# A shared pool of PSUM banks, weights prepared in other places, and the maximum pass of an attention for two heads at a time

## The chip, the core and the metric

The kernel runs on one core of one Trainium2 chip. The core has five engines that each run their own list of instructions in order and wait for each other by semaphores: PE multiplies matrices, DVE (VectorE), ACT (ScalarE) and POOL (GpSimd) work on vectors, SP issues most DMAs. The metric is the time of one execution in microseconds.

## What is computed

32 sequences of 128 channels by 512 positions go through a gated cross-attention with 8 heads of 64 and then through a FFN whose activations are rounded to 8 bits and whose weights are ternary. Shortened from the reference:

```python
x = x + tanh(g_xattn) * xattn(layernorm(x), ctx)
x = x + tanh(g_ffn) * ffn(layernorm(x))

# xattn, for each sequence
q = Wq @ x;  k, v = split(Wkv @ ctx);  heads of 64 rows
out = softmax(q^T k) v
return Wout @ out + bout

# ffn: each of the three products is
xq = act_quant(fwht(x))          # Hadamard transform, then 8 bits by the row's maximum
wq = clip(round(w / mean(abs(w))), -1, 1) * mean(abs(w))
# gate and up: 512 -> 2048;  down(silu(gate) * up): 2048 -> 512
```

## The kernel before

**An iteration.** One list, PLACE, gives every step a position in ticks. An iteration has 32 ticks, one for each block of scores (8 heads by 4 blocks of 128 keys). `run` adds an engine's lag to the positions, takes them modulo 32 and writes each engine's steps in that order; a step with a negative position works for a later sequence, one past 32 for an earlier one. So the list of one iteration holds three phases of different sequences side by side: A (names with a_) projects q, k and v of the next ones, finds the row maxima of the scores and spreads the heads by DMA; B (b_) computes scores, exponentials and the product with v; C (c_) is the FFN of an earlier one. 36 iterations are written, the outer ones in part. An engine never takes a later step first.

**Phase A.** A projection (`a_proj`) is three matmuls of 512 columns into one PSUM bank, since operands are split into an upper and a lower f16 half. ACT copies the upper half out of the bank (L730), DVE subtracts it and writes the lower half (L545), which frees the bank. `a_heads` on SP then issues 12 DMAs that put the halves of two heads into q1, k1 (upper q over upper q, upper k over lower k, 128 rows) and q2, k2. `a_max` takes a block of 128 queries of one head, multiplies q1 with k1 into a bank (L846), and DVE takes the maximum of each row (L552). There are 32 of these in an iteration. When the eight of two heads are done, `a_row` transposes them on PE (L853) and `a_maxrow` sends them to a row of q2 by DMA. The score matmuls (L866, L867) then come out with the maximum subtracted. The first scores of two heads wait for their 12 DMAs and for that row.

**PSUM.** The eight banks have fixed owners: psA (two banks) serves projections, maxima and `a_row`, in an order found by a small plan; psS (two) the scores; psO (one) the product with v; psX (one) the transposes of O, the output projection and the start of C; psC (two), in turn, gate, up and the rest of C. A matmul waits until the last user of its bank has been read.

**Phase C in short.** For each of four parts, gate and up are four matmuls each (L941); ACT takes tanh, DVE multiplies (L627, L635). `c_fly` is 14 butterflies on DVE (L647) over hb, `c_hT` and `c_had2` finish the Hadamard transform on PE, then come the rounding (L667), transposes and `c_down` (L992).

**Weights.** The three FFN weights are made ternary once, in pieces of 128x2048. For each matrix ACT sums absolute values of four pieces (L701), PE and DVE make the mean of that, and DVE rounds each piece in two passes (L514, L515): below minus half the mean, and above half of it less that. The steps of W_STEPS are spread evenly over the two iterations before and at the first scores.

## Time and profile before

| | us |
|---|---|
| median of three runs | 2544.77 (2543.12 to 2546.93) |
| the profiled execution | 2544.98 |
| its span, first to last instruction | 2543.1 |
| PE busy | 2247.9 (88%) |
| DVE busy | 2026.0 (80%) |
| ACT busy | 1695.2 (67%) |
| POOL busy | 1487.6 (58%) |

The span is what the trace covers; the profiled execution's own time is 1.9 us more. The end of a matmul in the trace is modelled: matmuls that follow each other start 0.2 us apart and are shown 0.38 us long, so what a matmul costs is read from start to start. The granted clock of PE has a mean of 0.942 over the span, where 1.00 is 2.4 GHz and 0.50 is 1.2 GHz.

### The profile page before, as it was taken

How to read it: one execution, taken by the hardware profiler on the slowest of the kernel's cores; microseconds unless marked ns; L12 is line 12 of the kernel's file. 1: busy time of each engine (PE TensorE's matmuls, PEld its weight loads, DVE VectorE, ACT ScalarE, POOL GpSimd, SP SyncE). 2: the span in 40 equal slices, each digit the busy share in tenths (PEclk: the TensorE clock that was granted, in tenths of full speed). 3: DMA queues.
4: the chain of work that ended last, by engine and by line, in shares of the span. 5: the costliest groups of instructions: out<-in, count | busy, mean ns of one | idle time of the engine just before them, and what ended most of it. 6: DMA issues, size and time to landing. Idle time of an engine off the chain costs nothing.

```text
span 2543.1 us, 57948 instructions
## 1 busy us (share of the span) xinstructions
PE 2247.9 (88%) x21510; PEld 1335.5 (53%) x21510; DVE 2026.0 (80%) x3822; ACT 1695.2 (67%) x2589; POOL 1487.6 (58%) x1382
## 2 busy tenths in 40 slices
PE   3668999999999989999999999998999999899986
PEld 0335555555555655555555555565555555555553
DVE  6778888788888778888878888877888887888865
ACT  2657767766766766776776676676677677667661
POOL 0566656665666566565666566656656566656560
PEclk7779999999999999999999999999999999999998
DMA  6421212112122221221211212222122121121200
...
DMA packets 144646, 146.81 MB, mean 58 GB/s; under 512 B 28912, under 2 KB 127984, under 8 KB 143088
## 3 DMA queue, kind: packets, MB, share of 16 engines
...
## 4 chain that ended last, share of the span: by engine, by line
PE 59%; DVE 17%; issue 11%; POOL 10%; ACT 2%; DMA 0%; SPq 0%; DVEq 0%; POOLq 0%; ACTq 0%
POOL P_hl L466 7%; PE psA L846 7%; DVE neg_max L552 5%; PE psS L867 5%; PE psC L941 5%; PE psS L866 5%; PE psC L969 5%; PE psC L992 5%; PE psX L903 4%; PE psO L882 4%; PE psO L884 3%; PE psO L883 3%; PE psA L791 3%; DVE hb L647 3%; PE psA L792 2%
## 5 line engine op out<-in xcount | busy, mean ns | idle before, releaser
L466 POOL TENSOR_TENSOR P_hl<-P,P_hl 128x512 f16<-128x512 f32 x1024 | 1227.0, 1222 | 594.8 <-ACT P_hl L746 594.0
L552 DVE TENSOR_REDUCE neg_max<-psA 128x1 f16<-128x512 f32 x1024 | 696.8, 687 | 312.4 <-PE psA L846 311.0
L739 ACT ACTIVATE P<-psS 128x512 f32<-128x512 f32 x1024 | 612.3, 598 | 400.1 <-PE psS L867 365.8
L746 ACT CAST P_hl<-P 128x1024 f16<-128x1024 f32 x512 | 536.1, 1047 | 31.4 <-ACT P L739 0.4
L846 PE MATMUL psA<-k,q 128*128 128x512 f16 x1024 | 409.3, 400 | 162.3 <-DVE neg_max L552 85.2
L882 PE MATMUL psO<-v_hi,P_hl 128*128 128x65 f16 x4096 | 442.7, 197 | 39.5 <-DVE O L574 25.7
L882 PEld LDWEIGHTS psO<-v_hi,P_hl 128*128 128x128 f16 x4096 | 387.2, 100 | 126.2 <-DVE O L574 85.7
L884 PE MATMUL psO<-v_hi,P_hl 128*128 128x65 f16 x4096 | 442.3, 197 | 0.0
L883 PE MATMUL psO<-v_lo,P_hl 128*128 128x64 f16 x4096 | 441.9, 196 | 0.0
L867 PE MATMUL psS<-q,k 65*128 65x512 f16 x1024 | 407.4, 398 | 0.0
L883 PEld LDWEIGHTS psO<-v_lo,P_hl 128*128 128x128 f16 x4096 | 385.6, 100 | 41.0 <-issue 1.9
L866 PE MATMUL psS<-q,k 128*128 128x512 f16 x1024 | 404.6, 395 | 1.0 <-DVE ws L522 1.0
L647 DVE TENSOR_TENSOR hb<-hb 128x512 f32<-128x512 f32 (+1 forms) x448 | 386.4, 886 | 1.4
L884 PEld LDWEIGHTS psO<-v_hi,P_hl 128*128 128x128 f16 x4096 | 385.4, 100 | 0.0
L846 PEld LDWEIGHTS psA<-k,q 128*128 128x128 f16 x1024 | 102.4, 100 | 300.6 <-DVE neg_max L552 129.1
L730 ACT CAST qk<-psA 128x512 f16<-128x512 f32 x256 | 149.8, 585 | 135.1 <-PE psA L793 128.2
L545 DVE TENSOR_TENSOR qk<-psA,qk 128x512 f16<-128x512 f32 x256 | 174.0, 680 | 10.4 <-ACT qk L730 10.4
L867 PEld LDWEIGHTS psS<-q,k 65*128 65x128 f16 x1024 | 103.4, 101 | 121.4 <-issue 17.4
L730 ACT CAST v_hi<-psA 128x512 f16<-128x512 f32 x128 | 75.3, 588 | 131.4 <-PE psA L793 130.5
L969 PE MATMUL psC<-had,hT 128*128 128x128 f32 x1024 | 140.8, 281 | 0.5 <-ACT hb L779 0.5
L969 PEld LDWEIGHTS psC<-had,hT 128*128 128x128 f32 x1024 | 130.1, 193 | 9.9 <-ACT hb L779 0.9
L941 PE MATMUL psC<-wg_t,xqT 128*128 128x512 fp8e4 x512 | 132.4, 381 | 2.4 <-DVE th L627 1.8
...
## 6 DMA issues: line engine op xcount, KB each, us to landing
...
```

What stands on the lines that cost most here:

```text
L466: G.tensor_tensor(P_hl[:, h % 2, 1, 2 * pr + k, :], P[:, c % 2, k * N:k * N + N], P_hl[:, h % 2, 0, 2 * pr + k, :], ALU.subtract).then_inc ...
L552: V.tensor_reduce(neg_max[:, i // NT, i % NT:i % NT + 1], a_bank("a_max", i), AX.X, ALU.max, negate=True).then_inc(max_taken, 1)
L647: V.tensor_tensor(o[:, :, sign, :], a[:, :, 0, :], a[:, :, 1, :], ALU.subtract if sign else ALU.add).then_inc(fly_v, 1)
L739: S.activation(P[:, c % 2, (jt % 2) * N:(jt % 2 + 1) * N], psS[:, u % 2, :], ACT.Exp).then_inc(p_done, 1)
L746: S.copy(P_hl[:, h % 2, 0, 2 * pr:2 * pr + 2, :], P[:, c % 2, :].rearrange("p (t i) -> p t i", t=2)).then_inc(p_hi, 1)
L846: mm(a_bank("a_max", i), q1[:, h, 128 * it:128 * it + 128], k1[:, h, :], start=True, stop=True).then_inc(max_filled, 1)
L866: mm(psS[:, use % 2, :], k1[:, h, keys], q1[:, h, :], start=True, stop=False)
L867: mm(psS[:, use % 2, :], k2[:, h, keys], q2[:, h, :], start=False, stop=True).then_inc(s_filled, 1)
L882: mm(out, hi, v_hi[:, par, jt, h, :], start=jt == 0 and it == 0, stop=False, skip_group_check=True)
L883: mm(out[:, 0:D], hi, v_lo[:, par, jt, h, :], start=False, stop=False, skip_group_check=True)
L884: last = mm(out, lo, v_hi[:, par, jt, h, :], start=False, stop=jt == NT - 1 and it == NT - 1, skip_group_check=True)
L969: last = mm(out[:, 128 * b:128 * b + 128], hT[:, 512 * q + 128 * b:512 * q + 128 * b + 128], had32[:], start=True, stop=True)
```

## The change

Three things change, in one diff.

**The maximum pass.** `a_max` now reads the upper halves straight from qk, where head 2j stands on partitions 0 to 63 and head 2j+1 on 64 to 127, and no longer the copies in q1 and k1. It issues two matmuls one after the other, each on 64 rows of the array, into two neighbouring banks; the lower half of k is left out of this product, which gives only the number to subtract. DVE reduces both banks in one instruction. There are 16 steps in place of 32, one every two ticks. They wait for ACT's copy of q and not for DMAs; the scores now wait for the DMAs of q1 and k1 themselves, and the projection of k waits for the maxima that read the old one.

**The pool.** psA, psX and psC become five banks of one pool. A plan (HOLD, STARTS, BANK) goes through all iterations in order of position and gives each use the bank, or pair of banks, that is free first by estimated holding times. `wait_for_bank` waits for the last user of each. Some positions and lags move with it.

**The weights.** They become steps of PLACE. ACT shifts each piece with a scale and a bias that rounds (`w_round`), DVE clamps it in place to one step on either side, and ACT takes the bias off and writes the ternary piece (`w_cast`). They begin eight ticks before the first scores and end 46 ticks after them.

```diff
-        psA = pb("psA", [128, 2, 512], F32)
+        POOLED = 5
+        ps = pb("ps", [128, POOLED, 512], F32)
         psS = pb("psS", [128, 2, 512], F32)
         psO = pb("psO", [128, 512], F32)
-        psX = pb("psX", [128, 512], F32)
-        psC = pb("psC", [128, 2, 512], F32)
...
-            for i in range(GROUP):
-                PLACE.append((8 * j - 17.2 + i, "a_max", GROUP * j + i))
+            for i in range(NT):
+                PLACE.append((8 * j - 17.2 + 2.0 * i, "a_max", NT * j + i))
...
-            PLACE.append(((53.8 + 0.45 * i if i < 6 else 59.2 + 0.12 * (i - 6) if i < 12 else 62.2 + 2.0 * (i - 12)), "c_fly", i))
+            PLACE.append(((53.8 + 0.45 * i if i < 6 else 59.2 + 0.42 * (i - 6) if i < 12 else 61.9 + 1.7 * (i - 12)), "c_fly", i))
...
+        PLACE += [(-40.0, "w_load", 0), (-40.0, "w_load", 1), (-40.0, "w_load", 2)]
+        for m in range(3):
+            w_at, i = -8.0 + 17.0 * m, 5 * m
+            for k in range(4):
+                PLACE.append((w_at + 1.3 * k, "w_abs", i + k))
+            PLACE += [(w_at + 2.0, "w_load", i + 3), (w_at + 6.4, "w_sum", m), (w_at + 7.2, "w_scale", m)]
+            for k in range(1, 5):
+                PLACE += [(w_at + 6.9 + 2.0 * k, "w_round", i + k), (w_at + 9.6 + 2.0 * k, "w_cast", i + k)]
...
+        WIDE = {"a_max": 2}
...
+        for t in range(-2, B + 3):
+            for pos, period, name, i in STARTS:
+                n = t - period
+                if 0 <= n < B and (n == 0 or name != "w_sum"):
+                    wide = WIDE.get(name, 1)
+                    ready = [max(free_at[b:b + wide]) for b in range(POOLED - wide + 1)]
+                    bank = ready.index(min(ready))
+                    own = range(bank, bank + wide)
+                    BANK[name, i, n] = bank
+                    USED_LAST[name, i, n] = [user[b] for b in own if user[b] is not None]
+                    for b in own:
+                        user[b] = (name, i, n)
+                        free_at[b] = max(ready[bank], TICKS * t + pos) + HOLD[name]
...
+            def w_round(n, par, i):
+                m = LOADS[i][0]
+                dve.wait_ge(raw_shifted, 4 * m + i % 5)
+                V.tensor_scalar(raw[i % 3], raw[i % 3], ROUND + 1.0, ROUND - 1.0, ALU.min, ALU.max).then_inc(raw_clamped, 1)
...
-                V.tensor_reduce(neg_max[:, i // NT, i % NT:i % NT + 1], a_bank("a_max", i), AX.X, ALU.max,
+                bank = BANK["a_max", i, n]
+                V.tensor_reduce(neg_max[:, 2 * j:2 * j + 2, it:it + 1], ps[:, bank:bank + 2, :], AX.X, ALU.max,
                                 negate=True).then_inc(max_taken, 1)
...
+                S.activation(raw[i % 3], raw[i % 3], ACT.Identity, bias=round32[:], scale=ws[:, 8 + m:9 + m]).then_inc(raw_shifted, 1)
...
+                S.activation(t, raw[i % 3], ACT.Copy, bias=-ROUND, saturate=False).then_inc(raw_rounded, 1)
...
+            def wait_for_bank(name, i, n):
+
+                for before in USED_LAST[name, i, n]:
+                    s, per, count = released(*before[0:2])
+                    at(pe, s, per, before[2], count)
+                    pe.sem_inc(pe_passed, 1)
...
+                    at(pe, proj_hi, J_USES, n, PROJ.index(("q", j)) + 1)
+                wait_for_bank("a_max", i, n)
+                for odd in range(2):
+                    own = slice(D * odd, D * odd + D)
+                    last = mm(ps[:, BANK["a_max", i, n] + odd, :], qk[own, 0, j, 128 * it:128 * it + 128], qk[own, 2, j, :],
+                              start=True, stop=True)
+                last.then_inc(max_filled, 1)
```

What this moves is shown at three places. On PE, late in an iteration, after the last part of gate and up, before (L791 to L793 is a projection, L846 a maximum, L866 and L867 the scores):

```order
L791 MATMUL psA<-c_hl,wqkv_hi 128x512
L792 MATMUL psA<-c_hl,wqkv_lo 128x512
L793 MATMUL psA<-c_hl,wqkv_hi 128x512
L846 MATMUL psA<-k,q 128x512
L866 MATMUL psS<-q,k 128x512
L867 MATMUL psS<-q,k 128x512
L791 MATMUL psA<-x_hl,wqkv_hi 128x512
L792 MATMUL psA<-x_hl,wqkv_lo 128x512
L793 MATMUL psA<-x_hl,wqkv_hi 128x512
L846 MATMUL psA<-k,q 128x512
L866 MATMUL psS<-q,k 128x512
L867 MATMUL psS<-q,k 128x512
```

and in the change, at the same place (L784 to L786 the projection, L836 the pair of maxima, L858 and L859 the scores):

```order
L858 MATMUL psS<-q,k 128x512
L859 MATMUL psS<-q,k 128x512
L784 MATMUL ps<-x_hl,wqkv_hi 128x512
L785 MATMUL ps<-x_hl,wqkv_lo 128x512
L786 MATMUL ps<-x_hl,wqkv_hi 128x512
L836 MATMUL ps<-qk 128x512 x2
L858 MATMUL psS<-q,k 128x512
L859 MATMUL psS<-q,k 128x512
```

A maximum stood ahead of each scores; now a pair stands behind the projection of q and the next scores have none.

On DVE at the same place, before (L538 is xn, L552 a maximum, L545 a lower half, L647 a butterfly):

```order
L538 TENSOR_SCALAR xn<-xt,a_mv,a_rs 128x512
L552 TENSOR_REDUCE neg_max<-psA 128x1 x2
L545 TENSOR_TENSOR qk<-psA,qk 128x512
L647 TENSOR_TENSOR hb<-hb 128x4x128 x2
L552 TENSOR_REDUCE neg_max<-psA 128x1
L647 TENSOR_TENSOR hb<-hb 128x2x256 x2
L647 TENSOR_TENSOR hb<-hb 128x512
L545 TENSOR_TENSOR qk<-psA,qk 128x512
L647 TENSOR_TENSOR hb<-hb 128x512
```

and in the change (L519, L535, L526 and L628 in the same order; L552 and L557 take a head's output from psO):

```order
L519 TENSOR_SCALAR xn<-xt,a_mv,a_rs 128x512
L535 TENSOR_REDUCE neg_max<-ps 128x2
L526 TENSOR_TENSOR qk<-ps,qk 128x512
L628 TENSOR_TENSOR hb<-hb 128x4x128
L526 TENSOR_TENSOR qk<-ps,qk 128x512
L628 TENSOR_TENSOR hb<-hb 128x4x128
L535 TENSOR_REDUCE neg_max<-ps 128x2
L628 TENSOR_TENSOR hb<-hb 128x2x256
L552 RECIPROCAL rsum<-psO 128x4
L557 TENSOR_TENSOR O<-psO,rsum 128x4x64
L628 TENSOR_TENSOR hb<-hb 128x2x256
L628 TENSOR_TENSOR hb<-hb 128x512 x2
```

The second lower half of k and q has moved from behind four butterflies to behind one, and the butterflies stand singly between other steps.

On DVE in the first iteration with scores, two pieces of a weight, before (L514 and L515 round it):

```order
L514 TENSOR_SCALAR th<-hb,ws 128x2048
L515 SCALAR_TENSOR_TENSOR wu_t<-hb,ws,th 128x2048
L552 TENSOR_REDUCE neg_max<-psA 128x1 x3
L560 TENSOR_SCALAR max_row<-psA 8x128
L514 TENSOR_SCALAR th<-hb,ws 128x2048
L515 SCALAR_TENSOR_TENSOR wu_t<-hb,ws,th 128x2048
L552 TENSOR_REDUCE neg_max<-psA 128x1
L545 TENSOR_TENSOR v_lo<-psA,v_hi 128x512
```

and on ACT in the change (L680 shifts, L686 writes the piece, L725 is an upper half, L734 an exponential, L741 its f16 copy):

```order
L680 ACTIVATE hT<-hT,round,ws 128x2048
L734 ACTIVATE P<-psS 128x512
L725 CAST qk<-ps 128x512
L686 ACTIVATE wg_t<-hb 128x2048
L734 ACTIVATE P<-psS 128x512
L741 CAST P_hl<-P 128x1024
L680 ACTIVATE hb<-hb,round,ws 128x2048
L734 ACTIVATE P<-psS 128x512
L686 ACTIVATE wg_t<-hT 128x2048
```

DVE's two passes have become two of ACT, between exponentials, and one clamp on DVE.

## Rows read from the trace of the kernel before

**Rows 1.** Stretches: length; busy (count) of PE, PEld, DVE, ACT, POOL; clock, DMA share, GB/s
```profile
0.00:71.60 71.60, 27.12 (x59) 6.33 (x60) 44.55 (x59) 23.71 (x33) 6.42 (x14) 0.68 0.60 203
71.60:165.60 94.00, 59.72 (x489) 30.76 (x487) 72.52 (x91) 54.38 (x78) 55.64 (x37) 0.77 0.35 108
165.60:234.60 69.00, 60.52 (x596) 34.25 (x597) 53.16 (x103) 47.73 (x72) 41.32 (x40) 0.95 0.18 47
983.90:1059.00 75.10, 69.22 (x677) 41.47 (x674) 61.14 (x119) 51.96 (x81) 46.05 (x44) 0.95 0.21 54
2473.20:2543.10 69.90, 45.87 (x295) 28.08 (x293) 34.95 (x69) 15.62 (x26) 5.83 (x8) 0.83 0.02 8
```

**Rows 2.** One iteration in two parts; then the maximum matmuls alone in the second
```profile
983.90:1038.20 54.30, 53.55 (x536) 33.32 (x533) 43.06 (x88) 39.29 (x62) 34.37 (x33) 1.00 0.23 61
1038.20:1059.00 20.80, 15.67 (x143) 8.15 (x142) 18.08 (x32) 12.66 (x20) 11.68 (x11) 0.84 0.15 37
1038.20:1059.00 20.80, 3.51 (x8) 0.76 (x8) 0.84 0.15 37
```

**Rows 3.** Timeline of PE there: start, us, instruction, idle before and its releaser
```profile
1044.01 0.39 PE L846 MATMUL psA<-k,q 128*128 128x512 f16 x1 [1.71 <-DVE neg_max L552]
1050.95 0.61 PE L846 MATMUL psA<-k,q 128*128 128x512 f16 x1 [2.54 <-DVE qk L545]
```

**Rows 4.** Timeline of DVE in the same stretch
```profile
1042.60 0.76 DVE L538 TENSOR_SCALAR xn<-xt,a_mv,a_rs 128x512 f32<-128x512 f32 x1
1043.28 0.68 DVE L552 TENSOR_REDUCE neg_max<-psA 128x1 f16<-128x512 f32 x1
1047.45 2.84 DVE L647 TENSOR_TENSOR hb<-hb 128x512 f32<-128x512 f32 x3
1050.21 0.68 DVE L545 TENSOR_TENSOR qk<-psA,qk 128x512 f16<-128x512 f32 x1
1052.32 1.28 DVE L552 TENSOR_REDUCE neg_max<-psA 128x1 f16<-128x512 f32 x2
```

**Rows 5.** A slice of 2.5 us just after these waits
```profile
1050.00:1052.50 2.50, 1.50 (x4) 0.33 (x5) 2.47 (x6) 0.06 (x1) 2.50 (x2) 0.50 0.00 0
```

**Rows 6.** Timeline of PE around a transpose of the maxima
```profile
1033.47 0.38 PE L867 MATMUL psS<-q,k 65*128 65x512 f16 x1
1033.69 1.03 PE L941 MATMUL psC<-wu_t,xqT 128*128 128x512 fp8e4 x4
1034.65 0.22 PE L853 MATMUL psA<-eye,neg_max 128*8 128x128 f16 x1
1034.80 0.66 PE L896 MATMUL psX<-eye,O 128*128 128x128 f32 x4
```

**Rows 7.** Groups by line and shape: busy us, mean ns, idle before them
```profile
L647 DVE TENSOR_TENSOR hb<-hb 128x512 f32<-128x512 f32 x384 | 292.7, 790 | 1.4
L647 DVE TENSOR_TENSOR hb<-hb 128x1024 f32<-128x1024 f32 x64 | 93.7, 1467 | 0.0
L514 DVE TENSOR_SCALAR th<-hb,ws 128x2048 bf16<-128x2048 f32 x8 | 11.3, 1413 | 0.0
L515 DVE SCALAR_TENSOR_TENSOR wu_t<-hb,ws,th 128x2048 fp8e4<-128x2048 f32 x3 | 8.6, 2866 | 0.1
L701 ACT ACTIVATE z<-hb 128x2048 f16<-128x2048 f32 x8 | 15.3, 1909 | 0.2 <-DMA hb<-in_w_gateT 0.2
L846 PEld LDWEIGHTS psA<-k,q 128*128 128x128 f16 x1024 | 102.4, 100 | 300.6 <-DVE neg_max L552 129.1
```

**Rows 8.** Timeline of SP's queue before the first score
```profile
22.80 1.19 SPq L391 DMA_DIRECT2D q<-qk  x2
30.52 1.16 SPq L391 DMA_DIRECT2D q<-qk  x2
57.80 0.76 SPq L400 DMA_DIRECT2D q<-max_row  x1
```

**Rows 9.** Timeline of PE after the last scores: a gate step
```profile
2507.34 1.02 PE L941 MATMUL psC<-wg_t,xqT 128*128 128x512 fp8e4 x4 [0.80 <-DVE th L627]
```

328 lines of the change are left out of this document (137 added, 191 removed).

## The prediction

> **What bounds the kernel now.** I began with the busy time by stage, from one start of an iteration's scores to the next. The span of 2543.1 us falls into 71.6 us before the first score, a first iteration of 94.0, a second of 69.0, thirty that fill 2238.6 us (74.6 each) and an end of 69.9 [rows 1]. So 88% of the time is one repeated iteration, and what the change does to that iteration decides.
>
> Such an iteration has two parts with different limits [rows 2]. In the first 54.3 us PE is busy 53.55 us at clock 1.00, DVE 43.06: PE is the bound. In the last 20.8 us PE is busy only 15.67 us, DVE 18.08, and the mean clock is 0.84: DVE is the bound. The second part is where gate, up and the butterflies of the FFN meet the projections and the maxima of the next element. PE's rows show it [rows 3]: a maximum tile waits 1.71 us for a reduction, another 2.54 us for a lower half, and takes 0.61 us in place of the usual 0.38 itself. DVE's rows say why [rows 4]: the reduction at 1043.28 stands behind xn, the lower half at 1050.21 behind 2.84 us of butterflies, and psA has just two banks, so PE, in order, can't go round them. The waiting also costs clock: after it, from 1050.0, the granted clock is 0.50, the 1.2 GHz level of the two [rows 5]. Two estimates from these rows: PE idles 20.8 - 15.67 = 5.1 us, and as a modelled end reaches 0.16 us past the next start (below), some seven stops make it 6.3 us of waiting. A mean clock of 0.84 is 2 x 0.16 x 20.8 = 6.7 us at the lower level; PE busy for three quarters of that would have done its 5.0 us in half, so 2.5 us go there.
>
> **The maximum pass on PE.** Before, two tiles of 512 columns cost two pitches. The pitch is 0.217 us: four L941 take 1.03, the last of them 0.38 from start to end, so three pitches are 0.65 [rows 6]. That is 0.43 us for two heads. After, two matmuls of 64 rows each stand side by side. Their price isn't in this trace. The nearest row is the transpose of the maxima, L853, the only matmul with another shape of tile (128*8 against 128*128) [rows 6]. The fifth pitch after 1033.69 would fall at 1034.56; L853 starts at 1034.65, so 0.09 us are lost going in. It holds PE until 1034.80, 0.15 us for 128 columns that at this pitch are 0.05, so 0.10 are lost coming out. I take that 0.19 for each visit to the halves, since each of the 16 pairs stands alone between full matmuls. If the two run together, a pair is 0.22 + 0.19 = 0.41 us: nothing is won on PE. If one runs after the other it is 0.43 + 0.19 = 0.62. Upper bound: each side drained to the modelled end of a matmul (0.38 - 0.22 = 0.16) and then a weight load that nothing hides (0.100 [rows 7]), so 0.43 + 2 x 0.26 = 0.95. Lower bound: no loss, 0.22. I take 0.41.
> The Trainium skill, "TensorEngine Tiling (Array Packing)", Key Properties, says that a change of tiling mode drains TensorE; the trace's 0.09 and 0.10 around L853 agree with it. Read alone, its promise that different tiles run in parallel would give 0.22 a pair, and over the 12 pairs in PE's part 12 x 0.19 = 2.3 us an iteration more gain than I count.
>
> **The read over two banks.** Two reductions in a row take 1.28 us, one is 0.68, so their pitch is 0.60 [rows 4]. For a read of 1024 the nearest pair of shapes is L647: 790 ns for 512 and 1467 for 1024, a ratio of 1.86 [rows 7]. 0.68 x 1.86 is 1.27 us alone, some 1.18 in a row, against 1.20 for two. I count 0.0 to 0.1 us a pair, at most 1.6 us an iteration, and 0.5 us in DVE's part (4 of 16 pairs: 8 of some 32 maxima lie there [rows 2]). The price: a reduction holds DVE 1.2 us at once, and both banks stay taken for that long.
>
> **The pool.** It takes nothing off an engine. It lets a projection stand in a bank that gate or up has left, and the new numbers put the two lower halves of k and q between the butterflies instead of behind them (the order of DVE shows it). But successive pairs are handed the same two banks, so a pair still waits for the reduction before it, two ticks back. DVE's work in that part, 18.08 us less 0.5, remains the floor; it can trail PE by about half a tick more than before (the second hT stands later and the last butterflies earlier), some 1.2 us. So the 20.8 us become at best 16.4, and 17.2 if a third of the half clock stays: I take 17.2, a gain of 3.6 us. Ends: 0 (no relief) and 6.3 (all the waiting gone). The first part stays at 54.3, since 12 x (0.41 - 0.43) is nil and PE has no waiting to lose there. The new semaphore increments ahead of the pool's matmuls ride on PE's sequencer; c_gate and c_up had the like before, with no loss between them (the four L941 start 0.22 after L867 [rows 6]).
>
> **The weights.** DVE's two passes over 12 pieces (1413 and 2866 ns in the rows [rows 7], some 51 us in all) become one clamp each, some 17 us by the first of these rows. ACT gets 24 passes more over 128x2048; by L701's 1909 ns [rows 7] that is 46 us. And they move: none but the first four sums now stands ahead of the first score. Before, SP issued the loads of the first heads from 22.80 and of the second from 30.52, 7.7 us apart, but the row of maxima, behind the third, left only at 57.80 [rows 8]: the third waited for projections that waited for DVE. Back to back the three end at 22.8 + 3 x 7.7 = 46, with x and ctx at 47; the row and its landing make 50. First score: 50 instead of 71.6, ends 46 and 62. The first iteration is then ACT's: 54.4 busy [rows 1] less 12.5 for its six sums is 41.9, plus 16 passes of 1.91 and eight sums of 2.1 gives 89; I take 88 for 94.0. The second gets 8 passes on ACT, 47.7 + 15.3 = 63 of 69 [rows 1], bunched behind the exponentials: 74, ends 69 and 80. At the end, gate's waits for a bank (0.80 [rows 9], three of them) go: 68 for 69.9.
>
> **Sum.** 50 + 88 + 74 + 30 x (74.6 - 3.6 = 71.0) + 68 = 2410. The profiled execution took 2544.98 us, 1.9 more than its span, and the median of the runs is 2544.77, the same. So 2412 us.
>
> **Rivals.** (a) The pool takes all the waiting and the clock stays up: 6.3 an iteration in place of 3.6, 30 x 2.7 = 81 less, 2331. For it: DVE has 11 us free in the first part [rows 2], into which its backlog could slide. Against it: the same pair of banks comes back, and the first hT waits for the butterflies. (b) The halves run one after the other: 0.62 a pair, 12 x 0.21 x 30 = 76 more, 2488. No row here speaks on it but that every matmul before follows the last by its full pitch. (c) The change doesn't do what it says: PE still stops behind each reduction, now of 1.2 us, and the 20.8 stay. 280 for the rest + 30 x 74.4 + 2 = 2514. For it: the reuse of two banks. (d) Slower: going to the halves and back drains PE in full and the halves run in turn, 0.95 a pair. Then 0.54 x 12 x 30 = 194 more, 2606; past 0.78 us a pair (133 us over 360 pairs is 0.37 on 0.41) the kernel is slower than before. Against it: the 0.19 around L853.
> The Trainium skill's drain, in the page above, is the mechanism of (d); by that rule alone, with no figure for it, (d) can't be excluded.
>
> **How the numbers follow.** My forecast, 2412 with its own range from 2360 to 2455, has 45%; (a) 18%, (b) 15%, (c) 12%, (d) 10%. The range is from 2318, which takes in (a) but for its deepest part, to 2518, which takes in (b) and (c) and leaves out (d). A measurement of this kernel tells apart about 0.2%. Faster by more: 0.87, all but (d) and a little of (c); within: 0.03; slower: 0.10.
>
> **What would show it.** Right: pairs start 0.40 to 0.45 us ahead of the next full matmul; the wide reduction reads 1.2 to 1.3 us; an iteration of 71 us with its last part near 17; first score near 50; ACT busy near nine tenths in the first iteration. Wrong: two starts of a pair 0.2 us apart (b), over 0.3 us lost at each side (d), waits of 2 us for a reduction still there (c), no half clock in steady state (a), or a first score at 60 or later, because something else than SP's order held it.

## The result, and the profile after

The changed kernel takes 2565.74 us (median of five, 2559.04 to 2571.53), the kernel before in the same comparison 2544.77 (2542.01 to 2548.46). The ratio is 1.008, with a 95% interval from 1.0059 to 1.0101: slower by 0.8%, where 2412 us had been forecast. The profiled execution has a span of 2564.0 us, 20.9 more than before.

The busy time by stage, the answer to [rows 1]: columns as there, and the fourth line is again one iteration in the steady state.

```profile
0.00:55.24 55.24, 18.77 (x60) 5.80 (x60) 28.12 (x42) 18.73 (x28) 5.09 (x13) 0.80 0.56 173
55.24:151.93 96.69, 60.95 (x488) 28.78 (x486) 42.17 (x61) 86.32 (x98) 38.19 (x36) 0.71 0.45 141
151.93:231.24 79.31, 65.97 (x599) 34.88 (x598) 60.13 (x96) 62.48 (x82) 47.59 (x43) 0.87 0.22 59
991.53:1067.93 76.40, 67.66 (x673) 39.41 (x672) 61.79 (x103) 51.26 (x82) 47.11 (x44) 0.98 0.21 54
2495.10:2564.00 68.90, 44.86 (x294) 29.84 (x292) 37.78 (x71) 16.31 (x27) 9.33 (x10) 0.81 0.02 8
```

The third iteration starts at 231.2 us, 4 us earlier than before (235.0 by the same mark, the second matmul of its first score tile); the forecast had it 23 earlier. The thirty that followed fill 2263.9 us, 75.5 each by the prediction's division, against 74.6 and the 71.0 forecast: 134 of the 154 us that the sum missed. That division counts the last element only up to its last score. From start to start over 29 whole iterations the numbers are 74.98 before and 76.04 after; these are used from here on.

The same iteration cut where [rows 2] cut it, at the 25th of its 32 score tiles; the third line holds the maximum matmuls alone.

```profile
991.53:1048.15 56.62, 53.24 (x531) 31.68 (x530) 42.19 (x77) 38.53 (x62) 33.37 (x32) 1.00 0.22 57
1048.15:1067.93 19.78, 14.41 (x143) 7.73 (x142) 19.60 (x27) 12.72 (x21) 13.74 (x12) 0.91 0.19 44
1048.15:1067.93 19.78, 1.57 (x8) 0.47 (x8) 0.91 0.19 44
```

The part that was DVE's is 1.0 us shorter, and DVE now works in 19.60 of its 19.78 us, where it had 18.08 of 20.80. The part that was PE's is 2.3 us longer here (2.1 in the mean), although PE is busy 0.3 us less in it: it now waits where it did not.

PE's timeline around a pair of maxima (start, length, instruction, count), the answer to [rows 6]; then two waits of the last part, to set beside [rows 3], and one of the first part.

```profile
1034.83 1.03 PE L928 MATMUL ps<-wu_t,xqT 128*128 128x512 fp8e4 x4
1035.79 0.39 PE L836 MATMUL ps<-qk 64*128 64x512 f16 x2
1036.11 0.39 PE L858 MATMUL psS<-q,k 128*128 128x512 f16 x1
...
1055.00 0.39 PE L836 MATMUL ps<-qk 64*128 64x512 f16 x2 [2.04 <-DVE neg_max L535]
1058.88 0.39 PE L836 MATMUL ps<-qk 64*128 64x512 f16 x2 [1.78 <-DVE neg_max L535]
...
1030.73 0.39 PE L836 MATMUL ps<-qk 64*128 64x512 f16 x2 [0.88 <-DVE neg_max L535]
```

The two matmuls of a pair end within the length of one, 0.39 us: they run side by side (over all 512 pairs the two starts lie 0.004 us apart). Four pitches of 0.217 after 1034.83 a next full matmul would start, at 1035.70, so going in costs 0.09; from the pair to the next full matmul it is 0.32, which is a pitch of 0.22 and 0.10 coming out. The three waits are all for the reduction of the pair before.

### The profile page after: what moved, and what is told of

The parts are those of the page before. It is cut to its first block, busy times and chain, and to the rows that moved or that the text cites. A ratio compares the mean times of both kernels' runs of the same rounds, so it can differ in the third digit from the quotient of the medians.

```text
span 2564.0 us, 59003 instructions
## 1 busy us (share of the span) xinstructions
PE 2221.0 (87%) x21510; PEld 1279.6 (50%) x21510; DVE 1990.0 (78%) x3296; ACT 1696.9 (66%) x2613; POOL 1506.3 (59%) x1382
## 4 chain that ended last, share of the span: by engine, by line
PE 57%; DVE 28%; issue 10%; ACT 2%; SPq 2%; DMA 1%; POOL 0%; DVEq 0%; POOLq 0%; ACTq 0%
DVE hb L628 11%; DVE neg_max L535 7%; PE ps L928 6%; PE psS L858 6%; PE psS L859 5%; PE ps L956 5%; PE ps L894 5%; PE ps L976 4%; PE ps L836 4%; PE ps L784 3%; PE psO L874 3%; PE psO L876 3%; PE psO L875 3%; PE ps L785 2%; PE ps L786 2%
## 5 line engine op out<-in xcount | busy, mean ns | idle before, releaser
L734 ACT ACTIVATE P<-psS 128x512 f32<-128x512 f32 x1024 | 612.3, 599 | 401.2 <-PE psS L859 396.4
L535 DVE TENSOR_REDUCE neg_max<-ps 128x2 f16<-128x1024 f32 x512 | 622.7, 1217 | 8.8 <-PE ps L836 8.6
L741 ACT CAST P_hl<-P 128x1024 f16<-128x1024 f32 x512 | 535.3, 1045 | 36.9 <-ACT P L734 0.4
L858 PE MATMUL psS<-q,k 128*128 128x512 f16 x1024 | 408.4, 399 | 32.8 <-ACT P L734 32.8
L628 DVE TENSOR_TENSOR hb<-hb 128x512 f32<-128x512 f32 (+1 forms) x448 | 416.1, 947 | 1.4
L859 PE MATMUL psS<-q,k 65*128 65x512 f16 x1024 | 408.2, 399 | 0.0
L836 PE MATMUL ps<-qk 64*128 64x512 f16 x1024 | 207.1, 398 | 168.8 <-DVE neg_max L535 152.8
L725 ACT CAST qk<-ps 128x512 f16<-128x512 f32 x256 | 149.5, 584 | 231.3 <-PE ps L786 231.2
L526 DVE TENSOR_TENSOR qk<-ps,qk 128x512 f16<-128x512 f32 x256 | 175.6, 686 | 70.7 <-ACT qk L725 64.3
L836 PEld LDWEIGHTS ps<-qk 64*128 64x128 f16 x1024 | 54.5, 93 | 324.3 <-issue 312.5
L634 DVE TENSOR_REDUCE cs<-hb 128x1 f32<-128x512 f32 x128 | 87.8, 686 | 127.2 <-ACT hb L772 124.5
L858 PEld LDWEIGHTS psS<-q,k 128*128 128x128 f16 x1024 | 101.8, 99 | 162.8 <-issue 69.5
L609 DVE SCALAR_TENSOR_TENSOR th<-th,ps 128x512 f32<-128x512 f32 x128 | 87.6, 685 | 73.0 <-ACT th L762 73.0
L748 ACT COPY OT<-ps 128x512 f32<-128x512 f32 x128 | 75.5, 590 | 101.4 <-PE ps L886 101.4
L956 PE MATMUL ps<-had,hT 128*128 128x128 f32 x1024 | 140.8, 281 | 0.0
```

The source lines that it names most:

```text
L535: V.tensor_reduce(neg_max[:, 2 * j:2 * j + 2, it:it + 1], ps[:, bank:bank + 2, :], AX.X, ALU.max, negate=True).then_inc(max_taken, 1)
L628: V.tensor_tensor(o[:, :, sign, :], a[:, :, 0, :], a[:, :, 1, :], ALU.subtract if sign else ALU.add).then_inc(fly_v, 1)
L734: S.activation(P[:, c % 2, (jt % 2) * N:(jt % 2 + 1) * N], psS[:, u % 2, :], ACT.Exp).then_inc(p_done, 1)
L741: S.copy(P_hl[:, h % 2, 0, 2 * pr:2 * pr + 2, :], P[:, c % 2, :].rearrange("p (t i) -> p t i", t=2)).then_inc(p_hi, 1)
L836: last = mm(ps[:, BANK["a_max", i, n] + odd, :], qk[own, 0, j, 128 * it:128 * it + 128], qk[own, 2, j, :], start=True, stop=True)
L858: mm(psS[:, use % 2, :], k1[:, h, keys], q1[:, h, :], start=True, stop=False)
```

## The experiments

Each kernel below was timed beside the kernel before; the ratio is to that. The first four columns come from the traces: where the third iteration starts, and the means over 29 steady iterations of the first 24 and the last 8 score tiles ("ticks") and of the whole. The two steady columns say which of the two parts an edit touched.

| kernel | third starts | first 24 | last 8 | iteration | median us | ratio, 95% interval |
|---|---|---|---|---|---|---|
| before | 235.0 | 54.28 | 20.70 | 74.98 | 2544.8 | 1 |
| changed | 231.2 | 56.35 | 19.69 | 76.04 | 2565.7 | 1.008 (1.0059 to 1.0101) |
| e1 weights only | 229.4 | 54.27 | 20.63 | 74.90 | 2541.1 | 0.9983 (0.9975 to 0.9992) |
| e2 single maxima | 224.9 | 54.26 | 19.66 | 73.91 | 2496.8 | 0.9811 (0.9798 to 0.9824) |
| e3 full array | 230.3 | 56.54 | 19.71 | 76.25 | 2571.6 | 1.0105 (1.0091 to 1.0119) |
| e4 two reads | 230.9 | 56.71 | 20.38 | 77.10 | 2599.5 | 1.0215 (1.0201 to 1.0229) |
| e5 other banks | 230.7 | 60.14 | 22.30 | 82.44 | 2756.4 | 1.0831 (1.0810 to 1.0851) |
| e6 free pair | 230.6 | 55.15 | 19.41 | 74.56 | 2518.2 | 0.9898 (0.9883 to 0.9913) |
| e7 pool, old places | 227.9 | 53.95 | 21.16 | 75.11 | 2537.5 | 0.9976 (0.9966 to 0.9985) |
| e8 earlier O | 230.4 | 54.68 | 23.44 | 78.12 | 2624.9 | 1.0313 (1.0295 to 1.0330) |
| e9 later FFN, single | 217.0 | 63.64 | 16.95 | 80.59 | 2689.7 | 1.0572 (1.0556 to 1.0588) |
| e10 later FFN, pairs | 227.7 | 64.51 | 17.10 | 81.62 | 2730.7 | 1.0724 (1.0699 to 1.0749) |
| e11 light POOL, pairs | 226.6 | 56.56 | 16.80 | 73.36 | 2478.7 | 0.9744 (0.9730 to 0.9759) |
| e12 light POOL, single | 222.0 | 54.18 | 18.53 | 72.72 | 2457.0 | 0.9659 (0.9643 to 0.9676) |
| e13 places, no pool | 239.8 | 61.45 | 23.75 | 85.20 | 2844.6 | 1.1176 (1.1156 to 1.1196) |
| e14 old projections | 224.7 | 54.11 | 20.89 | 75.00 | 2529.4 | 0.9941 (0.9925 to 0.9956) |
| e15 old butterflies | 226.7 | 54.72 | 20.73 | 75.45 | 2545.7 | 1.0002 (0.9993 to 1.0012) |
| e16 load first | 223.0 | 54.27 | 19.66 | 73.92 | 2494.3 | 0.9802 (0.9787 to 0.9818) |
| e17 split moved, single | 223.4 | 54.28 | 18.89 | 73.17 | 2473.9 | 0.9725 (0.9705 to 0.9746) |
| e18 split moved, pairs | 231.7 | 56.47 | 19.46 | 75.94 | 2560.2 | 1.0063 (1.0042 to 1.0083) |

### The change taken apart: e1, e2, e7, e13

e1 puts the spread weights alone into the kernel before.

```diff
-                V.scalar_tensor_tensor(t, raw[i % 3], ws[:, 4 + m:5 + m], w_below, ALU.is_gt,
-                                       ALU.subtract, saturate=False).then_inc(raw_rounded, 1)
+                V.tensor_scalar(raw[i % 3], raw[i % 3], ROUND + 1.0, ROUND - 1.0, ALU.min, ALU.max).then_inc(raw_clamped, 1)
...
+                PLACE += [(w_at + 6.9 + 2.0 * k, "w_round", i + k), (w_at + 9.6 + 2.0 * k, "w_cast", i + k)]
```

> The kernel before with the change's spread weights and nothing else: its two fixed sets of banks, its single maxima and its places stay. In the changed kernel the time up to the third iteration fell from 234.6 to 231.2 us, and each of the thirty iterations rose from 74.6 to 75.5. Theory T (the stretch before the steady state and the steady state are two separate matters, and the weights touch the first alone): first score near 55, up to the third iteration 228 to 234, steady 74.6 unchanged, so 2538 to 2545 us. Rival P (the pool and the pairs lengthen the first two iterations as they do the others, and the weights alone would give what was predicted for them): up to the third iteration 212 to 220, so 2522 to 2530 us.

2541.1 us, a steady iteration of 74.90, the third at 229.4. Theory T holds, but for the first score, which came at 58.1 us and not near 55: the weights touch the first stretch alone, and give 4 us.

e2 is the changed kernel with the maximum pass as before: one head, one bank, one read, one tick. With it go back its lag on DVE (0.55 tick for 0.95) and the time for which the plan holds its bank.

```diff
-        WIDE = {"a_max": 2}
+        WIDE = {}
...
-                    last = mm(ps[:, BANK["a_max", i, n] + odd, :], qk[own, 0, j, 128 * it:128 * it + 128], qk[own, 2, j, :],
-                              start=True, stop=True)
+                mm(bank_of("a_max", i, n), q1[:, h, 128 * it:128 * it + 128], k1[:, h, :], start=True,
+                   stop=True).then_inc(max_filled, 1)
```

> The changed kernel with the maximum pass as it was: one head at a time over the full array, one bank each, one step a tick, read bank by bank. The pool, the weights and the moved places stay. Theory T (what the pool was to give is lost because successive pairs stand in the same two banks, so PE can be only one reduction ahead of DVE): single maxima in five banks have two or three to run ahead into, so an iteration falls to 72 to 74, total 2450 to 2515 us. Rival M (the moved places and lags make the new stops, whatever the maxima are): an iteration of 75 or more, 2550 to 2580 us. Rival S (the prediction's term for the pool was right, and the pair costs more than its 0.41 us): 71, near 2430 us.

2496.8 us, 1.9% faster than before. So the change holds a gain of 44 us (pool and places, e1 to e2) and a loss of 69 us (the pairs, e2 to the changed kernel). One iteration of e2, cut as above:

```profile
964.33:1018.59 54.26, 53.42 (x532) 33.28 (x530) 43.01 (x88) 39.45 (x63) 32.67 (x32) 1.00 0.23 60
1018.59:1038.21 19.62, 14.46 (x144) 8.49 (x143) 18.91 (x32) 11.66 (x19) 12.98 (x12) 0.83 0.17 40
```

The first part is back at 54.26, the last is where the pairs had it. So the pairs' price lies in the first 24 ticks. PE's longest sum of waits over the whole run in the changed kernel (what waits, for whom; us, times, longest):

```profile
PE ps L836 <- DVE neg_max L535: 152.8, 107, 5.9
```

The same view of e2, where L831 is the maximum:

```profile
PE psO L868 <- DVE O L555: 146.1, 32, 4.8
PE ps L831 <- DVE neg_max L533: 6.9, 32, 0.7
```

With single maxima the waits for reductions ahead of a maximum go, and in their place one wait an iteration, of 4.6 us, stands ahead of the product with v.

e7 keeps e2's pool and returns every step but the weights' to the old places and lags; e13 is the reverse, the new places with the old fixed banks.

```diff
-            PLACE += [(8 * j - 31.15, "a_proj", ("k", j)), (8 * j - 29.95, "a_proj", ("q", j)),
+            PLACE += [(8 * j - 30.45, "a_proj", ("k", j)), (8 * j - 29.25, "a_proj", ("q", j)),
...
-            PLACE.append(((53.8 + 0.45 * i if i < 6 else 59.2 + 0.42 * (i - 6) if i < 12 else 61.9 + 1.7 * (i - 12)), "c_fly", i))
+            PLACE.append(((53.8 + 0.45 * i if i < 6 else 59.2 + 0.12 * (i - 6) if i < 12 else 62.2 + 2.0 * (i - 12)), "c_fly", i))
```

> The kernel with pool, spread weights and single maxima (2496.8 us), with the places and lags of the kernel before for everything but the weights. Theory Q (the pool gives the 44 us by itself): 2485 to 2510 us. Rival O (the moved lower halves and butterflies give them, with the pool only making room): 2525 to 2550 us, near the 2541.1 of the spread weights alone.

> The kernel before with the spread weights (2541.1 us) and the change's places and lags, but with its own fixed banks and single maxima, so without the pool. Pool with old places gave 2537.5 us, pool with new places 2496.8. Theory T (the pool and the places give only together: the projections can be ahead of the butterflies only where a bank is free for them): 2530 to 2570 us. Rival O (the order of DVE gives it all, the pool nothing): 2490 to 2515 us.

2537.5 and 2844.6 us. Together with e1 (2541.1) and e2 (2496.8) this is a square: the pool is worth 4 us at the old places and 348 at the new ones. Neither gives the 44 us alone. At the old places the pool does not shorten an iteration at all (75.11 against e1's 74.90). In e13 PE waits 262.1 us, 161 times, to start a projection behind a reduction: there the places put projections where the two old banks are still taken.

### Which of the places: e14, e15

e14 returns only the projections to their old places (the first pair of lines above, and the lag of the lower halves from 1.4 to 1.0), e15 only the butterflies and the first transpose of the hidden state (the second pair).

> Pool, spread weights, single maxima (2496.8 us) with the projections and their lower halves back at the places and lag of the kernel before; butterflies and the rest stay at the new ones. The prediction had counted on these lower halves standing between the butterflies. If they give the gain of the places: an iteration of 74.7 to 75.2 in place of 73.9, 2520 to 2540 us. If the butterflies do: 2490 to 2508 us.

> Pool, spread weights, single maxima (2496.8 us) with the second half's butterflies and the first transpose of the hidden state back at the places of the kernel before (0.12 tick apart in place of 0.42); the projections stay at the new ones. If the spreading of the butterflies gives the gain of the places: 2520 to 2540 us. If the lower halves of the projections do: 2490 to 2508 us.

2529.4 and 2545.7 us: each of the two, undone by itself, loses the gain of an iteration (75.00 and 75.45 for 73.91), e15 by more than was expected. The lower halves between the butterflies, on which the prediction counted, are needed, but so are the butterflies further apart. (In the orders of DVE shown with the change, five butterflies stand ahead of the second lower half before, not four.) Each move also changes the banks that the plan hands out; no run separates that.

### What a pair costs: e3, e4, e5, e6

e3 gives each pair the whole array, one head after the other, and keeps the rest.

```diff
-                    last = mm(ps[:, BANK["a_max", i, n] + odd, :], qk[own, 0, j, 128 * it:128 * it + 128], qk[own, 2, j, :],
+                    last = mm(ps[:, BANK["a_max", i, n] + odd, :], q1[:, 2 * j + odd, 128 * it:128 * it + 128],
+                              k1[:, 2 * j + odd, :], start=True, stop=True)
```

> The changed kernel, each pair as two matmuls of 128 rows over the whole array instead of two in its halves (operands q1 and k1; the pool, the wide read and the places stay). Theory T (a pair costs 0.41 us with its two changes of shape, against 2 x 0.216 = 0.43): the same within 0.5%, 2555 to 2577 us. Rival S (changing shape costs more than shows at the starts, such as weight loads that no longer run ahead): faster by 1% or more, below 2540 us.

2571.6: 0.2% slower than the pair in the halves, which is within the noise (the two intervals overlap). These pairs also wait for the DMAs of q1 and k1 again. The halves are not where the time went; 0.41 against 0.43 us a pair is what the trace gives for the two.

e4 splits the wide read, both banks still released by the second half.

```diff
-                V.tensor_reduce(neg_max[:, 2 * j:2 * j + 2, it:it + 1], ps[:, bank:bank + 2, :], AX.X, ALU.max,
+                for odd in range(2):
+                    last = V.tensor_reduce(neg_max[:, 2 * j + odd, it:it + 1], ps[:, bank + odd, :], AX.X, ALU.max, negate=True)
+                last.then_inc(max_taken, 1)
```

> The changed kernel with the reduction over two banks split in two of 512 columns, both released by the second as now. 16 x (1.28 - 1.22) = 1.0 us more of DVE an iteration. Theory T (DVE's order sets when the banks come free, and DVE has slack in much of the iteration): some 0.2 to 0.7 us an iteration more, 2570 to 2590 us. Rival W (it is the wide read itself that holds PE up): no change or faster, 2565 us or below.

2599.5, an iteration 1.06 us longer, above the expected range. By the means over 29 iterations DVE is busy 0.69 us more in the last part, which grows by 0.69, and 0.61 more in the first, which grows by 0.36: DVE's added work is passed on in full where it is the bound, and by more than half even where it has gaps. The wide read itself is a help.

e5 changes the choice of banks alone.

```diff
                     bank = ready.index(min(ready))
+                    if wide == 2:
+                        other = [b for b in range(POOLED - 1) if all(user[k] is None or user[k][0] != "a_max" for k in (b, b + 1))]
+                        other = [b for b in other if ready[b] <= TICKS * t + pos + 0.9]
+                        bank = min(other, key=lambda b: ready[b]) if other else bank
```

> The changed kernel, where only the choice of banks differs: a pair takes two banks that the pair before did not use, if such a place is free within 0.9 tick of its time. By the table, 52 of 64 pairs stood in a bank of the pair before; now 17 of 64 do. The trace of the changed kernel has PE waiting 152.8 us for reductions ahead of a pair. Theory T (each pair is held by the reduction of the pair before it in the same banks): these waits fall by half or more, an iteration from 76.0 to 74 to 75.3, total 2505 to 2545 us. Rival N (five banks are too few for reads that take two at once, and what the pairs gain the projections and the FFN lose): the same or slower, 2555 to 2620 us.

2756.4 us, far beyond the rival's range. Half of theory T came: PE's waits for reductions ahead of a pair fell from 152.8 to 11.8 us. But all of its waits ahead of a pair together rose from 168 to 254 us, and the first part of an iteration by 3.8. A pair that does not follow the pair before has to wait for two neighbours that others hold, as PE's waits show:

```profile
PE ps L840 <- DVE neg_max L539: 11.8, 4, 6.8
PE ps L840 <- DVE th L613: 55.8, 26, 2.4
PE ps L840 <- ACT hT L771: 42.5, 44, 1.3
PE ps L840 <- DVE xqT L605: 25.8, 16, 1.6
```

So the return to the same two banks was the better of the two choices tried; no other was.

e6 lets the two heads of a pair run together into any two single banks, each with its own read and release.

```diff
-        WIDE = {"a_max": 2}
+        WIDE = {}
+        STARTS = [(pos, period, name, k) for pos, period, name, i in STARTS
+                  for k in ((2 * i, 2 * i + 1) if name == "a_max" else (i,))]
...
+                for odd in range(2):
+                    at(dve, max_filled, M_USES, n, 2 * i + odd + 1)
```

> The changed kernel; the two heads still run together in the halves of the array, but into any two single banks, each read by a reduction of 512 columns and freed by itself. The pool, the weights and the places stay. The kernel with single maxima and the same pool ran at 2496.8 us, the changed one at 2565.7. Theory T (what costs is that two neighbouring banks are taken together and freed together by one read): most of the 69 us come back, 2495 to 2525 us. Rival B (it is the bunching: two maxima at one point of PE's order every second tick, of which the second's read ends later): 2545 to 2600 us.

2518.2 us: 47 of the pairs' 69 us come back, though DVE has its two short reads again. PE still waits for both banks before it starts a pair, so what e6 undoes is that the two must be neighbours and that one read gives both back: most of the price is that. The other 21 us, with 0.9 us of the first part (55.15 against 54.26) in them, are not taken apart: what is left between e6 and e2 is the bunching into every second tick, the halves, the lag on DVE and the holding time.

### What fills the last eight ticks: e8 to e12

e2's one wait is for O, and DVE reaches O behind two butterflies. e8 moves that step of DVE ahead of them.

```diff
-            PLACE.append((4 * h + 8.3, "b_o", h))
+            PLACE.append((4 * h + (7.15 if h == 5 else 8.3), "b_o", h))
```

> The kernel with pool, spread weights and single maxima (2496.8 us); on DVE the sixth head's normalisation (the division by the sums, which empties the one bank of the weighted values) goes ahead of the second half's first butterflies instead of behind two or three of them. In that kernel's trace PE waits for it once an iteration, 4.8 us, 146.1 us in all, and has hardly another wait; DVE starts it 3.0 us after the lower half ahead of it ended. Theory T (with the banks relieved, this one wait is all that is left between PE and its work): the wait falls by about 3 us an iteration, 71 in place of 73.9, total 2400 to 2425 us. Rival D (DVE's backlog in that stretch is what counts, and a butterfly pushed back by 0.6 us makes PE wait later for the transposes of the hidden state): 2470 to 2500 us.

2624.9 us, worse than either expectation. DVE's timeline there in e2:

```profile
1027.23 3.11 DVE L626 TENSOR_TENSOR hb<-hb 128x512 f32<-128x512 f32 x2
1030.46 0.42 DVE L555 TENSOR_TENSOR O<-psO,rsum 128x256 f32<-128x256 f32 x1
1031.40 2.01 DVE L626 TENSOR_TENSOR hb<-hb 128x512 f32<-128x512 f32 x3
```

And in the same place of e8:

```profile
1150.60 0.42 DVE L555 TENSOR_TENSOR O<-psO,rsum 128x256 f32<-128x256 f32 x1
1152.73 3.12 DVE L626 TENSOR_TENSOR hb<-hb 128x512 f32<-128x512 f32 x2
1156.38 4.15 DVE L626 TENSOR_TENSOR hb<-hb 128x512 f32<-128x512 f32 x3
```

O is early and the wait for it gone, but PE then stops for the last maximum of the row, 8.7 us in this iteration, since that reduction stands behind six butterflies. And the same three butterflies take 4.15 us in place of 2.01. The wait had only changed its place, and DVE had become slower. POOL's timeline says beside what: in e2 it idles from 1029.8 to 1035.06, which covers the three, and in e8 it works beside all of them.

```profile
1035.06 2.27 POOL L446 TENSOR_TENSOR P_hl<-P,P_hl 128x512 f16<-128x512 f32 x2 [5.27 <-ACT P_hl L738]
...
1155.28 3.15 POOL L446 TENSOR_TENSOR P_hl<-P,P_hl 128x512 f16<-128x512 f32 x2
1158.39 1.59 POOL L414 TENSOR_TENSOR x_hl<-xn,x_hl 128x512 f16<-128x512 f32 x1
```

e9 and e10 let the second half's butterflies and all of the FFN behind them stand up to two ticks later, without and with pairs; e9 also moves a weight load (below).

```diff
-            PLACE.append(((53.8 + 0.45 * i if i < 6 else 59.2 + 0.42 * (i - 6) if i < 12 else 61.9 + 1.7 * (i - 12)), "c_fly", i))
+            PLACE.append(((53.8 + 0.45 * i if i < 6 else 59.2 + 0.75 * (i - 6) if i < 12 else 63.9 + 1.7 * (i - 12)), "c_fly", i))
```

> The kernel with pool, spread weights and single maxima (2496.8 us) with two edits in stages of their own. First, SP issues the fourth weight load ahead of the third projections' transfers instead of behind them. In the changed kernel ACT waits 12.1 us for that load and the first score, which stands on PE behind the matmul of the weights' sum, comes at 55. Theory L: it comes at 47 to 50. Rival: something else holds it, 54 or later. Second, the second half's butterflies and everything of the FFN behind them stand up to two ticks later. In the kernel with single maxima DVE is busy 9.1 of 9.2 us while PE waits 4.7 us for it once an iteration, and in the twelve ticks behind that place it idles 6 us. Theory T (that backlog is the bound, and it can slide): an iteration of 71 to 72.5 in place of 73.9. Rival D (the work meets other waits there): 73.5 or more. Total by L and T 2405 to 2455 us; by L alone 2480 to 2490.

> The changed kernel, its pairs kept, with the second half's butterflies and the FFN behind them up to two ticks later, as the one edit. Theory T (what holds the pairs' banks is DVE's backlog in that stretch): an iteration of 73 to 75 in place of 76.0, total 2475 to 2535 us. Rival N (two neighbouring banks for each pair are too many of five wherever DVE's work stands; a choice of banks that spared the pair before cost 7%): 2555 to 2640 us.

2689.7 and 2730.7 us. The last eight ticks do fall, to 16.95 and 17.10, but the first 24 grow by 9.4 and 8.2: what slid met other work, and every place that moves also makes the table hand out other banks. The theory that the backlog can slide for nothing fell. Theory L of e9 came close: the first score at 51.0 us, 1 us past its range, and the third iteration at 217.0 instead of e2's 224.9.

e11 (pairs) and e12 (single maxima) ask about the slow butterflies: POOL forms the lower halves of the weights of attention for 64 of 512 columns, and the rest is left out.

```diff
-                    G.tensor_tensor(P_hl[:, h % 2, 1, 2 * pr + k, :], P[:, c % 2, k * N:k * N + N],
-                                    P_hl[:, h % 2, 0, 2 * pr + k, :], ALU.subtract).then_inc(p_lo, 1)
+                    G.tensor_tensor(P_hl[:, h % 2, 1, 2 * pr + k, 0:64], P[:, c % 2, k * N:k * N + 64],
+                                    P_hl[:, h % 2, 0, 2 * pr + k, 0:64], ALU.subtract).then_inc(p_lo, 1)
```

> The changed kernel with a part left out: POOL forms the lower half of the weights of attention for 64 of 512 columns only (the rest stays zero), so POOL is nearly idle and its P_hl steps end sooner. In the changed kernel a butterfly of 512 columns takes DVE 0.68 us with POOL idle and up to 1.5 with POOL busy, 13.0 us an iteration against 12.1 before and 10.6 if all were alone. Theory C (this meeting is on the path: the moved butterflies meet POOL more, and the 0.9 us are most of what an iteration grew): butterflies near 10.8 us, an iteration of 73 to 74.5 in place of 76.0, 2475 to 2520 us. Rival N (the time is set by the pairs' banks, and DVE's 2 us more are off the path): 75.3 or more, 2545 us or above.

> The kernel with pool, spread weights and single maxima (2496.8 us) with the same part left out: POOL does 64 of 512 columns of the lower half. Theory C (with single maxima DVE's backlog is the one bound, and the meeting with POOL stretches it): an iteration of 71 to 72.5 in place of 73.9, 2410 to 2455 us. Rival (the backlog does not depend on it): 73.3 or more, 2480 us or above. If the pair's and this kernel differ by as much as the full ones (69 us), the pair's price has nothing to do with POOL.

2478.7 and 2457.0 us: e11 as theory C had it, e12 about 2 us above its range (72.72 us an iteration for at most 72.5). With pairs the last eight ticks fall from 19.69 to 16.80, the first 24 stay (56.56). The last part of one iteration of e11, columns as above:

```profile
1017.22:1033.99 16.77, 12.60 (x144) 6.62 (x142) 16.59 (x27) 11.83 (x20) 6.37 (x12) 1.00 0.19 47
```

DVE's butterflies in the last part of the changed kernel, 1048.15 to 1067.94 (count, busy us, mean ns, idle before):

```profile
L628 DVE TENSOR_TENSOR hb<-hb 128x512 f32<-128x512 f32 x7 | 6.6, 958 | 0.0
L628 DVE TENSOR_TENSOR hb<-hb 128x1024 f32<-128x1024 f32 x2 | 3.6, 1784 | 0.0
```

And in that of e11:

```profile
L630 DVE TENSOR_TENSOR hb<-hb 128x512 f32<-128x512 f32 x7 | 5.4, 777 | 0.0
L630 DVE TENSOR_TENSOR hb<-hb 128x1024 f32<-128x1024 f32 x2 | 2.7, 1334 | 0.0
```

The same nine butterflies take 8.1 us in place of 10.2, PE does not fall to the lower clock in this iteration (1.00; 0.97 in the mean of 29, against 0.87 in the changed kernel), and DVE is still busy in 16.59 of 16.77 us. A rival, that POOL's own results come sooner and PE and ACT no longer wait for them, is too small: over the whole run PE waits 0.4 us for POOL's lower halves in the changed kernel and 0.8 in e2, ACT 3.2 and 2.2. With POOL light the pairs cost 22 us instead of 69: in the first part as much as ever (56.56 against 54.18), while in the last part they are then 1.7 us ahead of the single maxima.

### The weights' load, and a step of POOL: e16, e17, e18

e16 is e2 with the fourth weight load ahead of the third projections' transfers in SP's order.

```diff
-            PLACE += [(w_at + 2.0, "w_load", i + 3), (w_at + 6.4, "w_sum", m), (w_at + 7.2, "w_scale", m)]
+            PLACE += [(w_at + (2.0 if m else -0.2), "w_load", i + 3), (w_at + 6.4, "w_sum", m), (w_at + 7.2, "w_scale", m)]
```

> Pool, spread weights, single maxima (2496.8 us) with the fourth weight load ahead of the third projections' transfers in SP's order, as the one edit. In the kernel where this stood together with later butterflies the first score came at 51.0 in place of 56.2 and the third iteration at 217.0 in place of 224.9, though the steady state was longer. Theory: the same gain here, with the steady state unchanged, 2486 to 2492 us. Rival (the gain came from the later butterflies, or is given back): 2494 us or more.

2494.3 us. The first score comes at 52.4 instead of 56.2, the third iteration at 223.0 instead of 224.9: half of the gain is given back in the next two iterations, and the total, 2.5 us below e2 and within the noise, is at the rival's edge. Nor was SP's order all of the delay: the load is issued 8.4 us earlier than in e2 (37.35 for 45.76), but ACT can start on it only 3.9 us earlier (47.62 for 51.48).

e17 adds to e16 one move with all work in place: the split of the next context, where POOL spends 1.60 us beside the butterflies, 7 ticks earlier. e18 is that move alone in the changed kernel.

```diff
-                  (-35.6, "a_chi", 0), (-33.8, "a_clo", 0), (-33, "a_xhi", 0), (-32.5, "a_xlo", 0)]
+                  (-42.0, "a_chi", 0), (-41.0, "a_clo", 0), (-33, "a_xhi", 0), (-32.5, "a_xlo", 0)]
```

> The kernel of the last batch (pool, spread weights, single maxima, the fourth load first: 2494.3 us) with one step of POOL moved out of the butterflies' way, nothing left out: the split of the next context (ACT's upper half, POOL's lower half, 1.60 us at 1028.19 in the trace of the kernel with single maxima, beside butterflies that take 3.11 us for two) stands 7 ticks earlier, where POOL is idle. Theory C (butterflies beside POOL are on the path): 0.4 to 0.8 us an iteration less, 2470 to 2483 us. Rival (another of POOL's steps takes its place, or the wait for O stays): 2490 us or more.

> The changed kernel itself with the same single edit (the split of the next context 7 ticks earlier). With POOL nearly idle its last eight ticks fell from 19.7 to 16.8 us. Theory C: 0.4 to 1.0 us an iteration less, 2533 to 2553 us. Rival (nothing gained, since the lower halves of the weights of attention are what the butterflies meet): 2560 us or more.

e17: 2473.9 us, as theory C had it, 2.8% below the kernel before and the fastest kernel here that does all the work. The last eight ticks fall by 0.77 us, and two butterflies that took 3.11 us take 2.27:

```profile
1018.12 2.27 DVE L626 TENSOR_TENSOR hb<-hb 128x512 f32<-128x512 f32 x2
1020.52 0.42 DVE L555 TENSOR_TENSOR O<-psO,rsum 128x256 f32<-128x256 f32 x1
```

e18: 2560.2 us, an iteration 0.1 us shorter, within the noise of the changed kernel. With pairs the rival holds in its time, and its reason in part. By the means over 29 iterations the nine butterflies of the last part do get shorter, 8.9 us for 9.9, but the five of the first part take 4.3 for 3.4, since POOL's lower halves now run beside them: the meeting moved. In e17 the first five stay at 3.4 us.

## Why the prediction was wrong, step by step

**The pair on PE: right.** 0.41 us were forecast and 0.41 stand in the rows above, 0.09 going in and 0.10 coming out as around the transpose of the maxima in [rows 6]; e3 shows no difference clear of noise. (L853 was not the only matmul of another shape, as the prediction has it: L867 in the same rows is 65*128, and the next full matmul starts a plain 0.22 after it.) Rival (b), halves in turn, and rival (d), 0.95 a pair, are out. The sign of (d) came true by another mechanism.

**The wide read: right.** 1.22 us in the timeline and 1217 ns in the mean of 512, against 1.27 alone and 1.18 in a row. The ratio of 1.86 that the 1.27 came from was taken from butterflies that partly ran beside POOL; those that did not take 0.68 and 1.21 us in the trace before, and their ratio of 1.78 gives 1.21. The 0.5 us for DVE's part were loose too: four pairs at 0.1 us are 0.4.

**"The first part stays at 54.3, since ... PE has no waiting to lose there": wrong, by 2.1 us an iteration, some 62 of the 154 us that the sum missed** (by the means over 29 iterations, which make 6 us more of it in all than the division above). The prediction named the price (both banks are held for the length of the read) and put nothing down for it, since PE did not wait there before. DVE's timeline of the changed kernel ahead of the wait at 1030.73 shows how it arises:

```profile
1027.11 0.67 DVE L587 TENSOR_REDUCE cs<-ps 128x1 f32<-128x512 f32 x1
1028.62 0.68 DVE L526 TENSOR_TENSOR v_lo<-ps,v_hi 128x512 f16<-128x512 f32 x1
1029.22 1.22 DVE L535 TENSOR_REDUCE neg_max<-ps 128x2 f16<-128x1024 f32 x1
```

The pair that this read belongs to was written at 1026.9. Its read stands behind the chain of small steps after the first Hadamard product and behind a lower half, ends at 1030.44, and only then may the next pair start. With one bank a head PE would have had other banks to go into; e2, with the same pool, has 54.26 us in this part. e11 shows that POOL has no share in it, e3 that the halves have none, e5 that another choice among the five banks was no way out, and e6 that separate banks and reads give back 1.2 of the 2.1 us.

**The pool's 3.6 us an iteration: 1.0 came; some 78 of the 154 us.** The mechanism was right: PE moved ahead until DVE had no gap left (19.60 of 19.78 us), and as the prediction's "at best" said, DVE's work there is the floor. Mis-sized was that floor. It was taken as 17.6 us from [rows 2]; it became 19.6. The nine butterflies of that part rose from 8.8 us to 10.2 (8.9 to 9.9 in the mean of 29 iterations), and xn from 0.76 [rows 4] to 1.35. The butterflies before, from 1038.20 to 1059.00 (columns as with e11, where those after are shown), and xn after:

```profile
L647 DVE TENSOR_TENSOR hb<-hb 128x512 f32<-128x512 f32 x7 | 5.8, 848 | 0.0
L647 DVE TENSOR_TENSOR hb<-hb 128x1024 f32<-128x1024 f32 x2 | 3.0, 1520 | 0.0
...
1052.22 1.35 DVE L519 TENSOR_SCALAR xn<-xt,a_mv,a_rs 128x512 f32<-128x512 f32 x1
```

They rose because they meet more of POOL's work: it ran beside these butterflies for 5.0 us an iteration before and for 7.5 after, by the same means, and POOL is busier in that part, 13.74 us against 11.68 [rows 2]. That PE, ACT and so POOL's lower halves are now earlier against DVE is the likely reason; no run shows it. Alone, a butterfly of 512 columns takes 0.67 us; the 189 that met no POOL work never took over 0.69, the other 195 took 1.02 in the mean and up to 1.65. The group over the whole run, the answer to [rows 7]:

```profile
L535 DVE TENSOR_REDUCE neg_max<-ps 128x2 f16<-128x1024 f32 x512 | 622.7, 1217 | 8.8 <-PE ps L836 8.6
L628 DVE TENSOR_TENSOR hb<-hb 128x512 f32<-128x512 f32 x384 | 318.0, 849 | 1.4
L628 DVE TENSOR_TENSOR hb<-hb 128x1024 f32<-128x1024 f32 x64 | 98.1, 1535 | 0.1
```

790 and 1467 ns before, 849 and 1535 after: the means in [rows 7] held the sign of it already, since [rows 4] has three butterflies in 2.84 us and a butterfly alone takes 0.67. With POOL light (e11) the part takes 16.8 us, where 16.4 to 17.2 had been worked out. e17 gains with one POOL step moved, so the meeting is on the path with all work in place, though there without pairs; with pairs only e11, which leaves work out, shows it.

The Trainium skill, "SBUF — State Buffer", Who interferes with whom, says that a DVE instruction with two SBUF inputs contends with a GpSimd instruction that reads SBUF. The trace agrees: butterflies (two inputs in SBUF) go from 0.67 to 1.65 us at most, while the reductions of two banks stay at 1.22 us with POOL idle or busy. Weighed against [rows 4], that rule would have made the floor a range, not a number.

**The clock: wrong.** A third of the half clock was to stay. In the last part shown the mean is 0.91 for 0.84 [rows 2], 3.6 us at the lower level for 6.7 by the prediction's own reckoning; but these two iterations flatter the change. Over 29 iterations the means are 0.87 and 0.86, 5.1 us for 5.9: most of it stayed.

**Up to the third iteration: 231.2 us for 212.** First score: 55.2 for 50. The term was built on the transfers of heads and on the row of maxima; the row did leave at 44.93 us, about as worked out, but the fourth weight load stands behind the third heads' transfers in SP's queue. SP's queue there, beside [rows 8]:

```profile
44.93 0.76 SPq L380 DMA_DIRECT2D q<-max_row  x1
45.73 0.39 SPq L350 DMA_DIRECT2D hb<-in_w_gateT  x1
```

ACT's timeline, and PE's, where that load is waited for:

```profile
51.53 1.91 ACT L694 ACTIVATE z<-hb 128x2048 f16<-128x2048 f32 x1 [12.09 <-DMA hb<-in_w_gateT]
```
```profile
53.78 0.58 PE L795 MATMUL ps<-ws,ones 128*128 128x1 f32 x2 [7.11 <-DVE ws L485]
```

The sum of that piece is the last of the four that the prediction itself let stand ahead of the first score; that its load had to come through SP's queue first was left out. e16 confirms it for 3.9 us of the first score, of which 1.9 last, in the kernel with single maxima. First iteration: 96.7 for 88, with ACT busy 86.3 where 89 were counted: the work was right, and ACT's own waits (loads 5.9 us, PE 3.2) were counted at nothing. The second, 79.3 for 74, has the 62.5 us of ACT that were counted. Without pairs (e2) the two take 168.7 in place of 176.0, so 7.3 of the 14 missing are the pairs' again.

**The end: right.** 68.9 us for 68, and PE's waits of [rows 9], 1.8 us in all, are gone.

**The rivals.** (c), no relief because the same two banks return, came nearest: its waits of 2 us are there. But its 2514 us did not hold the loss in the first part, and e5, the one other choice of banks tried, was worse than the return to the same ones. (a) needed DVE's backlog to slide into the first part; e9 and e10 show what that costs. The rival that was missing is the pairs' second price: banks and not PE, which lets DVE's delay pass on to PE even in the part where PE is the bound.
